# Four transformer-like layers on one core: a new order of the light phases, shared copies of the projections, and selection rows written by VectorE

**Profile.** How to read it: one execution, slowest core, us unless ns; L and a number is a source line. 1 busy time by engine, 2 the same in 40 slices (tenths; PEclk the granted TensorE clock), 3 DMA queues, 4 the chain that set the end, 5 groups by cost and what they waited for, 6 DMA issues and landing times. The chain is left out here.

```text
span 549.1 us, 9302 instructions
## 1 busy us (share of the span) xinstructions
PE 434.4 (79%) x3196; PEld 283.1 (52%) x3196; DVE 316.5 (58%) x854; ACT 282.0 (51%) x597; POOL 177.9 (32%) x226
## 2 busy tenths in 40 slices
PE   2885888889898988888978868847887768877865
PEld 2552354556465555555566536424444556756643
DVE  2478774435754366543556585737767676575621
ACT  2322354374453645527444845623756655767653
POOL 2901221231623217562566252302222322231200
PEclk9988899999999999989988988976889998999996
DMA  8914200000000000013001300223030313040000
GB/s 248 219 9 46 31 1 1 1 1 1 0 1 2 2 0 1 2 34 82 1 1 35 82 0 2 63 69 96 20 87 27 99 33 91 1 106 30 2 11 10
DMA packets 33014, 21.24 MB, mean 39 GB/s; under 512 B 22472, under 2 KB 31048, under 8 KB 31432
## 3 DMA queue, kind: packets, MB, share of 16 engines
q1 hardware_dynamic: 32968, 20.65, 15.7%
HBM read 16.97 MB, written 3.67 MB: 38 GB/s over the span
## 5 line engine op out<-in xcount | busy, mean ns | idle before, releaser
L911 ACT ACTIVATE pt<-psum 128x512 f32<-128x512 f32 (+1 forms) x192 | 106.0, 556 | 91.0 <-PE psum L1450 40.5
L1080 DVE TENSOR_REDUCE negm<-psum 128x2 f32<-128x512 f32 x128 | 84.4, 685 | 36.6 <-PE psum L1398 19.0
L707 POOL TENSOR_TENSOR pairsum<-pt 128x256 f32<-128x256 f32 x64 | 46.7, 730 | 152.5 <-ACT pt L911 151.7
L718 POOL COPY big<-mT 32x1024 bf16<-32x1024 bf16 x32 | 33.4, 1043 | 115.0 <-ACT mT L903 114.5
L1426 PE MATMUL psum<-big 128*128 128x256 bf16 (+1 forms) x256 | 50.8, 268 | 12.0 <-POOL big L718 9.7
L1077 DVE TENSOR_REDUCE negm<-psum 128x3 f32<-128x384 f32 x64 | 35.2, 554 | 20.4 <-PE psum L1386 20.0
L1445 PE MATMUL psum<-big 64*128 64x256 f32 x256 | 40.5, 408 | 2.9 <-ACT pt L911 2.9
L1121 DVE TENSOR_TENSOR oT<-psum,rden 128x256 f32<-128x256 f32 x64 | 26.7, 418 | 26.8 <-ACT rden L927 23.9
L1349 PE MATMUL psum<-hT,pt 128*128 128x256 f32 x128 | 36.8, 422 | 1.6 <-DVE pt L1049 0.8
L1007 DVE SCALAR_TENSOR_TENSOR xT<-psum,mods_all,xb 128x256 f32<-128x256 f32 x20 | 9.7, 484 | 48.4 <-PE psum L1538 31.5
L1474 PE MATMUL psum<-pt,room 128*64 128x256 f32 x256 | 36.5, 408 | 0.0
(11 more groups left out here) (184 smaller groups left out, 902.4 us busy)
## 6 DMA issues: line engine op xcount, KB each, us to landing
big<-scratch SPq DMA_DIRECT2D x48, 192.0 KB
scratch<-room SPq DMA_DIRECT2D x48, 64.0 KB, 2.0
adj_s<-adj SPq DMA_DIRECT2D x16, 110.0 KB, 3.9
w0s<-w SPq DMA_DIRECT2D x1, 1536.0 KB, 9.8
w3s<-w SPq DMA_DIRECT2D x1, 1088.0 KB, 12.4
room<-wqk SPq DMA_DIRECT2D x2, 512.0 KB, 7.0
xT<-x_t SPq DMA_DIRECT2D x4, 128.0 KB, 7.2
w1s<-w SPq DMA_DIRECT2D x1, 512.0 KB, 10.2
```

Of the source, the lines that this page charges most:

```text
L707: nc.gpsimd.tensor_tensor(pairsum[:, u % SUM_RING, :], pt[:, pt_slot(u), 0:T], pt[:, pt_slot(u), T:2 * T], ALU.add).then_inc(pairsum_ready, 1)
L718: nc.gpsimd.tensor_copy(stacks[SHIFT_ROW:128, b % ROOMS, 0, GH * g:GH * (g + 1), :], mT[SHIFT_ROW:128, at % 2, :].unsqueeze(1).broadcast_t ...
L911: nc.scalar.activation(pt[:, pt_slot(u), 0:width], psum[:, ST_BANK + u % 2, 0:width], ACT.Exp, scale=EXP_SCALE[layer]).then_inc(pt_ready, 1)
L1080: ins = nc.vector.tensor_reduce(negm[:, g, 0:NT, j], bk.rearrange("p (q k) -> p q k", q=NT), AX_X, ALU.max, negate=True)
```

**Starting point.**

| what | value |
|---|---|
| median of 3 runs | 552.02 us (548.39 to 552.18) |
| the profiled execution | 550.9 us |
| its span of instructions | 549.1 us |
| TensorE matmul busy | 434.4 us (79%) |
| VectorE, ScalarE, GpSimd busy | 316.5, 282.0, 177.9 us |
| mean granted TensorE clock | 0.938 of full speed |

**Task.**

```
# layer 0: adaLN block, head width 64
x = x + g_msa * attention(modulate(ln(x)));  x = x + g_mlp * (gelu(h @ W1 + b1) @ W2 + b2)
# layer 1: graph attention over the first 20 nodes, d = 0, 1
self_feat = concat(x, q) @ W_self.T + b_self;  kv = self_feat[:, :20]
aff = where(adj.sum(-1) > 0, q1.k1 / sqrt(8), NEG) + adj @ w_bias + b_bias
out += einsum('hgf,bnhf->bnhg', Wout[d], softmax(aff) @ kv);  x = x + relu(self_feat + out)
# layer 2: modulated layer norm, attention with head width 8, softmax / sqrt(128)
# layer 3: adaLN block, head width 8, causal attention, mlp of width 512
```

**Modification.** It does the following:

1. The fixed list of light phases becomes a choice by readiness and urgency, made in each step. `edges` and `layer1` get a lane of their own beside it. `edges` starts only when attention (0,0) has had 24 ticks. `STACK_TICKS` falls from 18 to 12. The projection begins two ticks before its attention ends, in three chunks. `qkv` issues its value product three ticks after the other, and the turned maxima of layer 0 come one step earlier. In the planner's table the steps fall from 446 to 422. Side work gets one of the two PSUM banks (`W_BANK_OF`).
2. Copies of `G`: VectorE copies the even ones, ScalarE the odd ones (each from PSUM), and GpSimd casts all eight to `qk0b`.
3. Layer 1: `vbd` has 32 columns for each block in place of 128, written to 32 rows of PSUM each, both directions accumulated there. `mask2` shrinks to 128x32, VectorE adds two results in place of four, and turns, copies and products lie on ticks written out by hand.
4. Where a room becomes stacks, GpSimd clears rows 64 to 95 only, half of the columns at `i` = 14 and half at `i` = 22, and VectorE writes the four selection rows at `i` = 22. The SyncE queue waits for each half by itself.
5. The product for V waits only for the load of `w0` (`w0_in`), `edges` for `wbias_in`.

The steps (first to last) of some phases in the planner's two tables:

| phase | before | after |
|---|---|---|
| edges 0 to 3 | 14 to 39 | 32 to 63 |
| attention (0,0), (0,1), (0,2), (0,3) start | 8, 40, 72, 104 | 9, 41, 73, 105 |
| attention (2,0), (2,1), (2,2), (2,3) start | 144, 182, 227, 258 | 136, 167, 198, 233 |
| attention (3,0), (3,1), (3,2), (3,3) start | 289, 320, 351, 382 | 264, 295, 326, 357 |
| qkv (2,2), (2,3), (3,0) end | 209, 230, 262 | 173, 221, 246 |
| layer1 2, layer1 3 | 137 to 152, 178 to 197 | 137 to 160, 185 to 208 |
| steps with two attentions | 199 | 223 |
| last attention ends, last step | 433, 445 | 408, 421 |

```diff
-L1_MASK, L1_MAX, L1_EXP, L1_SUM, L1_WEIGHTS, L1_TURN, L1_COPY, L1_Y, L1_ADD = 1, 2, 3, 4, 4, 5, 6, 7, 8
+L1_MASK, L1_MAX, L1_EXP, L1_SUM = 1, 2, 3, 4
+L1_WEIGHTS, L1_TURN, L1_COPY = [4, 5, 8, 10], [5, 7, 10, 12], [6, 8, 11, 13]
+L1_Y, L1_ADD = [9, 14], [10, 15]
-STACK_TICKS = 18
+STACK_TICKS = 12
+PROJECT_CHUNKS = {0: [(0, 3), (3, 6), (6, 8)], 2: [(0, 2), (2, 3), (3, 4)], 3: [(0, 2), (2, 3), (3, 4)]}
+PROJECT_EARLY = 2
...
+        if name == "edges":
+            return ticks.get(("attention", 0, 0), 0) >= EDGE_TICKS
...
+            phase = next((p for p in SIDE if p not in ended), None)
+            if turn == 0 and phase and (phase in ticks or can_start(phase)):
                 tick(phase)
...
-                    sp.wait_ge(st_full, U_BASE[ATTENTIONS[B + a - ROOMS]] + H)
                     if a < ROOMS:
-                        sp.wait_ge(stack_zero, ZERO_STEPS * (a + 1))
+                        sp.wait_ge(stack_zero, 4 * a + 2)
+                    else:
+                        sp.wait_ge(st_full, U_BASE[ATTENTIONS[B + a - ROOMS]] + H)
...
+                def gv(b):                                   # GpSimd
+                    for n in range(H // 2):
+                        yield
+                        pool.wait_ge((g_by_dve, g_by_act)[n % 2], H // 4 * b + n // 2 + 1)
+                        if n == 0 and b >= ROOMS:
+                            pool.wait_ge(s_full, U_BASE[0, b - ROOMS] + H)
+                        nc.gpsimd.tensor_copy(qk0b[:, b % ROOMS, n], qk0[:, b % ROOMS, n]).then_inc(gb_ready, 1)
...
-                        act.wait_ge(g_ready, H // 2 * b + n + 1)
-                        nc.scalar.copy(qk0b[:, b % ROOMS, n], qk0[:, b % ROOMS, n]).then_inc(gb_ready, 1)
+                        if n % 2:
+                            act.wait_ge(g_full, H // 2 * b + n + 1)
+                            nc.scalar.copy(qk0[:, b % ROOMS, n], s_bank("G", n, b).rearrange(
+                                "p (s t) -> p s t", s=2)).then_inc(g_by_act, 1)
...
+                        if layer == 0 and b >= B - ROOMS and i == ST_LAG + H:     # VectorE
+                            dve.wait_ge(st_full, U_BASE[layer, b] + H)
+                            by_half = sel[SHIFT_ROW:128].unsqueeze(2).broadcast_to([128 - SHIFT_ROW, GH, NT, 128])
+                            for g in range(GROUPS):
+                                keys = stacks[SHIFT_ROW:128, b % ROOMS, 1, GH * g:GH * (g + 1), :]
+                                nc.vector.tensor_copy(keys.rearrange("p h (n t) -> p h n t", n=NT), by_half
+                                                      ).then_inc(stack_sel, 1)
...
-                            for c in range(4):
-                                ins = nc.tensor.matmul(bank(key)[:, 0:128], vbd[:, d, c, :],
-                                                       wT[:, w % 2, c * 128:(c + 1) * 128],
-                                                       start=(c == 0), stop=(c == 3))
+                            for d in range(2):
+                                for c in range(4):
+                                    ins = nc.tensor.matmul(bank(key)[32 * c:32 * (c + 1), 0:128], vbd[:, d, c, :],
+                                                           wT[:, d, c * 128:(c + 1) * 128],
+                                                           start=(d == 0), stop=(d == 1))
```

More of the change, by code:

```diff
@@ L109, with urgency @@
-STACK_TICKS = 18
+FEEDS = {"0b": ("mlp", 0), "2a": ("qkv", 2), "3a": ("qkv", 3), "3b": ("mlp", 3)}
+NEEDS = {"0b": ("project", 0), "2a": ("layer1",), "2b": ("project", 2), "3a": ("norm", "2b"), "3b": ("project", 3)}
+def urgency(phase):
+    name, *args = phase
+    if name == "norm" and args[0] == "0a":
+        return 0 if args[1] < ROOMS else 4
+    if name in ("project", "norm") and args[0] != "3b":
+        return {"project": 1, "2b": 2, "2a": 3, "3a": 3, "0b": 5}[name if name == "project" else args[0]]
+    return {"edges": 6, "late mods": 7, "layer1": 5, "norm": 8, "qkv": 9, "mlp": 9}[name]
@@ new lines @@
+LIGHT = sorted([("late mods",)] + [(name, b) for name in ("edges", "layer1") for b in range(B)]
+               + [("norm", name, b) for name in ("0a", "0b", "2a", "2b", "3a", "3b") for b in range(B)]
+               + [("project", *a) for a in ATTENTIONS] + [("qkv", layer, b) for layer in (2, 3) for b in range(B)]
+               + [("mlp", layer, b) for layer in (0, 3) for b in range(B)], key=urgency)
+FM_TICK = 6
+Y_TICK = 2
+PROJECT_CHUNKS = {0: [(0, 3), (3, 6), (6, 8)], 2: [(0, 2), (2, 3), (3, 4)], 3: [(0, 2), (2, 3), (3, 4)]}
@@ L110 @@
+PROJECT_EARLY = 2
+TICKS = {"late mods": 2, "norm": FM_TICK + 2, "edges": 8, "gv": H // 2 + 2 * NT + 1, "attention": 2 * STEPS, "project": len(PROJECT_CHUNKS[0]) + 1,
+         "mlp": Y_TICK + 2, "layer1": L1_START + L1_TICKS, "qkv": 5}
+STACK_TICKS = 12
 EXTRA_EVERY = 4
@@ L120, in pt_slot, with mT_step_of @@
 def pt_slot(u):
-    return u % PT_RING if u < FIRST_LATE else (u - FIRST_LATE) % PT_LATE_RING
+    return u % PT_RING if u < FIRST_LATE else (u - FIRST_LATE + PT_RING) % PT_LATE_RING
 def pt_before(u):
     return next((v for v in range(u - 1, -1, -1) if pt_slot(v) == pt_slot(u)), None)
[L129 to L152, removed]
+SIDE = [("edges", b) for b in range(B)] + [("layer1", b) for b in range(B)]
+def mT_step_of(layer, group):
+    return GH * (group + 1) - (layer == 0)
 SCORE_TICKS = 2 * H - 1
+EDGE_TICKS = 24
 def schedule():
@@ L198, in schedule @@
         for turn in range(2 if extra else 1):
-            phase = next((p for p in LIGHT if p not in ended), None)
-            if phase and (phase in ticks or can_start(phase)) and (turn == 0 or phase in begun or phase not in ticks):
+            phase = next_light()
+            if phase and (turn == 0 or phase in begun or phase not in ticks):
+                tick(phase)
+            phase = next((p for p in SIDE if p not in ended), None)
+            if turn == 0 and phase and (phase in ticks or can_start(phase)):
                 tick(phase)
```

344 lines of the change are left out of this document (194 added, 150 removed).

**After the run.** The edit saved 4.5% of the run time.

The changed kernel takes 526.82 us (524.52 to 528.69) against 552.1 us (548.39 to 552.75) for the kernel before, measured beside it: ratio 0.9553, 95% interval 0.9497 to 0.961. The forecast was 531 us. The profiled execution has a span of 525.1 us at a mean granted clock of 0.934.

A forecast was written before the change was run, and what follows sets the result against it. TensorE was taken to carry the time, unequally full, with late phases stopping those behind. Terms -4 - 7 - 12 + 4 + 2 - 2 - 2 = -21 from 550.9 us gave 529.9, median 531 us; 8-in-10 range 508 to 549.

The forecast's parts named there:

- its likeliest case: Whole kernel: the forecast of 531 us holds, between 522 and 541 us; chance 0.50.
- The smaller `y1`: Layer 1: 16 units of 0.99 us become 8 of 1.0, 8 us less TensorE work; -7 us taken.
- Shared copies: Copies of `G`: GpSimd casts of 1.16 us delay first pairs, the first scores to near 28 us; +4 us.
- Edges moved: Start, 20 to 80 us: VectorE's `edges` work leaves steps 14 to 39 for 32 to 63; -4 us, other end 0.
- TensorE's share from 20 to 80 us: Sign in the profile at the start: TensorE's busy share rises from 77% to 84%.
- Rooms that become stacks: Room preparation: VectorE gets GpSimd's copies, at most 8.3 us, half beside a full TensorE; +2 us, loads 0.
- Fewer steps: Mostly 320 to 400 us: 24 more steps have two attentions, TensorE fuller; -12 us, ends 0 and -20.
- Handovers to stacks: Stack loads: the 5.61 us stop goes, (2,3) waits some 4 us; -2 us, ends -5.6 and +5.
- The last projection: Kernel's end: 2 of 8 products remain behind the last head, where VectorE waited 2.95 us; -2 us.
- GpSimd didn't become the bound: Rival in layer 0: GpSimd's casts become the bound and stop TensorE, 564 us; chance 0.12.
- The dense steps didn't give it back: Rival: fewer steps give nothing and VectorE holds up the moved edges, -5 us, 547 us; chance 0.20.
- The clock came back: Rival: full 20 us in the middle, 5.4 at the start, -5.6 for handovers, 519 us; chance 0.18.

The follow-up runs named there:

- the run with the old copies: The changed kernel with VectorE copying all eight `G`, ScalarE casting all eight and GpSimd none: 519.9 us, ratio 0.9462 to the kernel before.
- late constants: The changed kernel, GpSimd casts kept, with five GpSimd memsets that nothing needs early moved into its late mods phase: 522.22 us, ratio 0.9432 to the kernel before.
- the wide mask: The changed kernel with 128-column blocks of `y1` again, `mask2` and `vbd` full: 536.23 us, ratio 0.9745 to the kernel before.

**Why the prediction was right, and where it was not.**

The time came out 4 us below the forecast (526.8 for 531) and inside its likeliest case. The nearness of the sum is in part luck. By steps:

- *The smaller `y1`*: forecast -7, measured -9.7, of which some 2 us are GpSimd's smaller `mask2` at the start, so right in size. All the same the row taken for the price, a value product with twice the moving columns, was too dear: 16 instructions took 0.65 us with their tail (8 groups, 5.6 us busy), not 1.0.
- *Shared copies*: forecast +4, measured +6.6 (4.6 by the ratios). The price of the cast was over-estimated (1.16 us from the two-input row; it took 0.62), and the start under-estimated: the stop of 6.02 us came as said (first scores at 25.87 us, 28 forecast; the smaller `mask2` gave the 2 us), but the low clock behind it was left out. The 769 ns of the Trainium skill (GPSIMD Engine Reference, Elementwise — side-by-side cycle accounting) was nearer than my row, and still above the 623 ns here.
- *Edges moved*: forecast -4, measured -3.0. TensorE's share from 20 to 80 us did not rise to 84% as the prediction said it would; it fell to 70%. The first stop lies in that window, but that is not all of it: in the run with the old copies, without the stop, it is 75%, still under the 77% of before. That reading of the gain failed. Only the experiment that moves nothing but the edges shows their worth.
- *Rooms that become stacks*: forecast +2, with a lower bound of 0 for the loads, "so nobody waits for it". This step failed as a reason. It counted the steps from `qkv`, but with the old rooms the load waits for the clearing, which comes later. In the new order the part is worth 14 us, since the new order starts (2,0) and (2,1) 8 and 15 steps earlier and the old release of the loads would not have met that. The prediction held all the same, since the sum was made with the loads on time: it took the handovers of (2,0) and (2,1) as free and booked the gain under *fewer steps*.
- *Fewer steps*: forecast -12, at 320 to 400 us. The order with its early loads gave 22 to 26 us (without them 12). It didn't come where it was forecast. The last exponential of (2,0) ends at 302.6 us in place of 321.3, that is 19 us ahead; those of (2,1), (2,2) and (3,3) are 16, 25 and 22 us ahead. So nearly all was won by 321 us, in layer 0's dense stretch and the two handovers, and 320 to 400 us only kept it, at the same clock of 0.82.
- *Handovers to stacks*: forecast -2 with one stop of 4 us for (2,3). Measured are three stops of 18.3 us. The need of 16 us was right. The step that failed is the price of a step: 0.9 us was a mean of before, while the 12 steps in front of (2,3) are single ones. There (2,2) gives an exponential in every second step, and five such pairs lie between 354.96 and 361.25 us, 0.63 us a step. Twelve steps are 7.6 us, so 8.4 us are missing, not 5; 8.95 were measured. The direction was named ("two more handovers wait as well"), and the run with 18 steps sizes it: 7.4 us.
- *The last projection*: forecast -2, right by the wait; no run takes it alone. VectorE waits 0.79 us for it, 2.95 before:

```profile
511.70 0.48 DVE L1065 SCALAR_TENSOR_TENSOR xT<-psum,mods_all,xb 128x256 f32<-128x256 f32 x1 [0.79 <-PE psum L1613]
```

- *The rivals*: GpSimd didn't become the bound. It is busy 187.7 us, 205 were forecast, and TensorE waited 8.5 us for casts in all, 6.02 of them once. The dense steps didn't give it back: from 100 to 320 us TensorE is as busy as before with 9% more matmuls. The clock came back in none of the stretches for good: from 320 to 400 us it is 0.82 as before, and slices at 6 and 7 tenths stand in the middle where none were forecast. Nor is a stretch without its stop enough: without the 6.02 us stop the start has 0.97 with the old copies, but 0.86 with late constants. The busy times came out at 15.3 us less for TensorE (8 forecast), 9.0 for VectorE and 8.6 for ScalarE (10 each).

So the forecast owes its nearness to errors of both signs: a term of order that was too small by 10 us or more, against handovers and a start that cost more.

**What to carry to other kernels.**

In a kernel that runs by an order written out beforehand, ask of each early start which transfer has to be there, and what releases it: a clearing moved forward by a few steps was worth 14 us in the order that needed it and cost 5 us in the order that did not. Count a handover in us of the very steps that lie in front of it, against a load whose time hardly changes (15 us here). A wait of 6 to 10 us costs more than itself: after the stop of 8.95 us the granted clock was 0.50 until 374 us, 4 us of work at the lower level. When work is moved to an idle engine, look at what stands in its queue at the moment the first piece is due. And when an experiment moves work out of the way, look at what it now stands beside, as with the late memsets and the wide mask.

**What the runs showed of the hardware that I had not expected.**

Four selection copies of 32x1024 bfloat16 took VectorE 1.44 us in the kernel before with the new rooms, where GpSimd was idle at that time, and in the same kernel 3.11 us the second time, beside GpSimd's memset. In the changed kernel they took 3.72 and 2.51 us, where GpSimd had the memset and layer 1's work to do:

```profile
222.29 3.72 DVE L1181 COPY big<-sel 32x1024 bf16<-32x1024 bf16 x4
...
271.79 2.51 DVE L1181 COPY big<-sel 32x1024 bf16<-32x1024 bf16 x4
```

GpSimd's own work of one form, beside the second four and behind them:

```profile
272.76 0.91 POOL L828 TENSOR_TENSOR wgt<-room,arec 128x320 f32<-128x320 f32 x1
...
276.25 0.73 POOL L828 TENSOR_TENSOR wgt<-room,arec 128x320 f32<-128x320 f32 x1
```

The Trainium skill (GPSIMD Engine Reference, Specifications) says that the two engines share SBUF interfaces; these rows point that way, and so does the 128x4 operation that took 2.00 us beside the late memsets in place of 0.17. But no run took GpSimd's work away from beside the same copies with all else unchanged, so it is not shown that they hinder each other, nor how. The prediction's 8.3 us at most for VectorE's copies were 6.2. And a cast of 128x512 with one input takes GpSimd 623 ns, hardly longer than ScalarE's 611.
